# A mixture-of-experts and attention kernel: own staging for split weights, ranks behind logits, fetches ahead of the zero blocks, closer routing of the last sequence

### Which function is being tuned?

```python
x = x + 0.5 * ffn(layernorm(x))
x = x + attention(layernorm(x))      # causal, rotary positions, q/k/v/o projections
x = x + 0.5 * ffn(layernorm(x))

def ffn(x):
    xn = layernorm(x) * gamma + beta
    idx, combine = top-2 experts of softmax(xn @ Wg.T), their two shares
    y_e = gelu(xn @ W1[e] + b1[e]) @ W2[e] + b2[e]
    return x + sum over the two chosen experts of share * y_e
```

### What does the change do?

- Weight splitting: each of experts 3 to 6 gets a staging place of its own in tiles that attention uses later, expert 7 uses the first `wr` buffer ahead of expert 0, and the parts of experts 0 to 2 stay in `wr`, where the first three jobs use them without a load. The waits on all weight stores and on the bias store leave the front of the SP queue; the bias store goes behind the padding. A job from 3 to 7 waits for its own expert's store and for the bias store before its load.
- Front: the ranks of a batch come right behind its logits on TensorE, and the third batch's ranks ahead of the transposes of sequences 5 to 7 and of the bias products. The splits are put in other places of ScalarE's and VectorE's programs.
- The results of sequences 2 and 3 are fetched before the 64 zero blocks are written; VectorE takes four maxima ahead of `rotate(1)`.
- Step 7 of attention (the last sequence) does the routing of sequence 6 three to four steps earlier and its logits ahead of `uT1`; the job list's hooks move by four steps. The last sequence's hooks move from jobs 0 to 6 to jobs 0 to 4 of the second pass, its last `turn_u` and `divide` ahead of the pass, its scatter behind the return of job 0 instead of job 3.
- The final additions of sequences 3 and 6 move from VectorE to GpSimd.

The diff, cut to its core (of the two `end_attention` functions the first is ScalarE's and the second TensorE's; VectorE's moves likewise):

```diff
+POOLED = (3, 6)
...
+SPLITS = (3, 4, 5, 6, 7, 1, 2, 0)
+KEPT = 3
...
+def routing_at(t):
+
+    names = ("make_z", "turn_z", "logits", "choose", "rank", "number", "exp", "shares")
+    return dict(zip(names, (15, 18, 20, 21, 24, 25, 28, 30) if t < SEQS - 1 else (12, 14, 16, 17, 20, 21, 24, 30)))
...
+        routing = [("uT1", t), ("logits", last), ("q2T3", t), ("qT3", late), ("rank", last)]
+        if nxt == SEQS:
+            routing = [("logits", last), ("uT1", t), ("rank", last), ("q2T3", t)]
...
+        split_at = {3: kT[:, 0].rearrange("p h s -> p (h s)"), 4: kT[:, 1].rearrange("p h s -> p (h s)"),
+                    5: got[:].rearrange("p a i c d -> p (a i c d)").bitcast(F32R),
+                    6: qT[:].rearrange("p g s -> p (g s)"), 7: wr[:, 0, 0:4 * F].bitcast(F32R)}
+        split_at.update({e: wr[:, e, 0:4 * F].bitcast(F32R) for e in range(KEPT)})
...
-            for e in range(4):
+            for e in SPLITS[:4]:
                 load_raw(e)
-            for e in range(EXPERTS):
-                sp.wait_ge(w_lo_ready, e + 1)
-                sp.dma_start(wsplit[e, :, 0:4 * F], wr[:, e % 3, 0:4 * F]).then_inc(w_stored[e % 3], 16)
-                if e + 4 < EXPERTS:
-                    sp.wait_ge(b1_turned, e + 1)
-                    load_raw(e + 4)
-            sp.wait_ge(bias_ready, 1)
-            sp.dma_start(wsplit.rearrange("e p c -> p e c")[:, :, 4 * F:WROW], bias[:]).then_inc(bias_stored, 16)
-            sp.wait_ge(bias_stored, 16)
-            for k in range(3):
-                sp.wait_ge(w_stored[k], 16 * len(range(k, EXPERTS, 3)))
+            for n, e in enumerate(SPLITS):
+                sp.wait_ge(w_lo_ready, n + 1)
+                sp.dma_start(wsplit[e, :, 0:4 * F], split_at[e].bitcast(F32)).then_inc(w_stored[e], 16)
+                if n + 4 < EXPERTS:
+                    sp.wait_ge(b1_turned, n + 1)
+                    load_raw(SPLITS[n + 4])
+
+            def store_bias():
+                sp.wait_ge(bias_ready, 1)
+                sp.dma_start(wsplit.rearrange("e p c -> p e c")[:, :, 4 * F:WROW], bias[:]).then_inc(bias_stored, 16)
...
                 def weights(j):
+                    if f == 0 and j < KEPT:
+                        return
+                    if f == 0 and j < EXPERTS:
+                        sp.wait_ge(w_stored[j], 16)
+                        sp.wait_ge(bias_stored, 16)
...
                     pad_rows()
+                    store_bias()
                     sp.wait_ge(scattered[0], scatters_done(0, 0))
...
             ffn(0)
+            for s in range(2, 4):
+                fetch(0, s, JOBS)
             blank_blocks()
-            for s in range(2, SEQS):
+            for s in range(4, SEQS):
                 fetch(0, s, JOBS)
...
                 return_rows(JOBS + j)
-                if j == 1:
+                if j == 0:
                     res_scale(SEQS - 1)
                     make_res(SEQS - 1)
-                if j == 3:
                     scatter(1, SEQS - 1)
+            for s in POOLED:
+                results = got_of(1, s)
+                pool.wait_ge(gathered_again[s], 16)
+                pool.wait_ge(shares_ready, len(BATCHES) + s + 1)
+                link(pool.tensor_tensor(results, results, share[:, 1, s, :, :, None]
+                                        .broadcast_to([P, TILES, CHOICES, D]), ALU.mult))
+                link(pool.tensor_tensor(X[:, s], X[:, s], results[:, :, 0], ALU.add))
+                pool.tensor_tensor(X[:, s], X[:, s], results[:, :, 1], ALU.add).then_inc(combined_too, 1)
...
             def end_attention(j, c):
 
                 s = SEQS - 1
-                if (j, c) == (1, 1):
+                if (j, c) == (0, 0):
                     take("aT", s, (aoT, misc()))
-                if (j, c) == (2, 2):
+                if (j, c) == (0, 3):
                     make_z(1, s)
-                if (j, c) == (3, 0):
+                if (j, c) == (1, 1):
                     take_z(s)
-                if (j, c) == (5, 1):
+                if (j, c) == (3, 1):
                     exp_gates(len(BATCHES) + s, (s,))
...
             front_take_z(4)
-            weights_hi(0)
             exp_gates(0, BATCHES[0])
+            for e in SPLITS[:4]:
+                weights_hi(e)
+            exp_gates(1, BATCHES[1])
+            weights_hi(SPLITS[4])
+            exp_gates(2, BATCHES[2])
             for s in range(5, SEQS):
                 make_z(0, s)
                 front_take_z(s)
-                weights_hi(s - 4) if s < 7 else None
-            exp_gates(1, BATCHES[1])
+            for e in SPLITS[5:]:
+                weights_hi(e)
+            exp_gates(3, BATCHES[3])
             act.wait_ge(res_scaled, 1)
             for s in range(SEQS):
                 front_res(s)
...
             front(2)
-            weights_lo(0)
+            for e in SPLITS[:2]:
+                weights_lo(e)
             make_shares(0, 0, BATCHES[0])
-            weights_lo(1)
+            for e in SPLITS[2:4]:
+                weights_lo(e)
             make_shares(1, 0, BATCHES[1])
+            weights_lo(SPLITS[4])
+            make_shares(2, 0, BATCHES[2])
             front(3)
...
+            take_maxes(0, range(4))
             rotate(1)
+            take_maxes(0, range(4, NMAX))
             stack(1, True)
-            take_maxes(0, range(NMAX))
             stack(1, False)
...
             def up(M):
                 J, c = divmod(M, CHUNKS)
                 if c == 0:
-                    pe.wait_ge(w_loaded[J % 3], 16 * (J // 3 + 1))
+                    if J < KEPT:
+                        pe.wait_ge(w_lo_ready, EXPERTS)
+                    else:
+                        pe.wait_ge(w_loaded[J % 3], 16 * (J // 3))
...
             def end_attention(j, c):
 
                 s = SEQS - 1
+                if (j, c) == (0, 0):
+                    turn_o(s)
                 if (j, c) == (0, 1):
-                    turn_u(s, 3)
-                if (j, c) == (1, 0):
-                    turn_o(s)
+                    project_o(s)
+                if (j, c) == (1, 1):
+                    turn_z(s)
                 if (j, c) == (1, 2):
-                    project_o(s)
-                if (j, c) == (2, 3):
-                    turn_z(s)
-                if (j, c) == (3, 1):
                     make_logits(s)
-                if (j, c) == (4, 1):
+                if (j, c) == (2, 1):
                     make_ranks(s)
...
-            front_tokens(range(5))
-            front_make_logits(4)
+            front_z(0)
+            front_z(1)
+            front_make_logits(0)
+            front_z(2)
+            front_make_logits(1)
             pe.wait_ge(consts_cast, 1)
             front_ranks(BATCHES[0])
+            front_z(3)
+            front_make_logits(2)
+            front_z(4)
+            front_make_logits(3)
             front_ranks(BATCHES[1])
+            front_make_logits(4)
+            front_ranks(BATCHES[2])
+            for e in SPLITS[:4]:
+                turn_b1(e)
             for s in range(5, SEQS):
                 front_z(s)
                 front_make_logits(s)
-            for e in range(2):
-                turn_b1(e)
-            front_ranks(BATCHES[2])
-            for e in range(2, 4):
-                turn_b1(e)
             front_ranks(BATCHES[3])
```

More of the change, by code:

```diff
@@ L120, in misc_order @@
         late = 1 if t == 0 else -1
-        for name, s in (("uT0", t), ("nT", nx2), ("q2T2", t), ("qT2", late), ("qkv0", nx2), ("qkv1", nx2),
-                        ("zT", last), ("uT1", t), ("logits", last), ("q2T3", t), ("qT3", late),
-                        ("rank", last)):
+        routing = [("uT1", t), ("logits", last), ("q2T3", t), ("qT3", late), ("rank", last)]
+        if nxt == SEQS:
+            routing = [("logits", last), ("uT1", t), ("rank", last), ("q2T3", t)]
+        for name, s in [("uT0", t), ("nT", nx2), ("q2T2", t), ("qT2", late), ("qkv0", nx2), ("qkv1", nx2),
+                        ("zT", last)] + routing:
             if 0 <= s < SEQS:
@@ L251, in build @@
         arrived = probs[:].rearrange("p a h s -> p (a h) s")
+        split_at = {3: kT[:, 0].rearrange("p h s -> p (h s)"), 4: kT[:, 1].rearrange("p h s -> p (h s)"),
+                    5: got[:].rearrange("p a i c d -> p (a i c d)").bitcast(F32R),
+                    6: qT[:].rearrange("p g s -> p (g s)"), 7: wr[:, 0, 0:4 * F].bitcast(F32R)}
+        split_at.update({e: wr[:, e, 0:4 * F].bitcast(F32R) for e in range(KEPT)})
         def w1_f(e):
-            return arrived[:, 2 * (e % 4)]
+            return arrived[:, 2 * (SPLITS.index(e) % 4)]
         def w2_f(e):
-            return arrived[:, 2 * (e % 4) + 1]
+            return arrived[:, 2 * (SPLITS.index(e) % 4) + 1]
         const_loaded = sem("const_loaded")
@@ L272, in build @@
         bias_stored = sem("bias_stored")
-        w_stored = [sem(f"w_stored{k}") for k in range(3)]
+        w_stored = [sem(f"w_stored{e}") for e in range(EXPERTS)]
```

(110 more changed lines are left out.)

11 lines of the change are left out of this document (3 added, 8 removed).

### Where does the old version spend its time?

How to read it: one execution, slowest core, us unless ns; L and a number is a source line. 1 busy time by engine, 2 the same in 40 slices (tenths; PEclk the granted TensorE clock), 3 DMA queues, 4 the chain that set the end, 5 groups by cost and what they waited for, 6 DMA issues and landing times.

```text
span 1147.1 us, 15872 instructions
## 1 busy us (share of the span) xinstructions
PE 850.4 (74%) x5185; PEld 590.8 (52%) x5215; DVE 644.9 (56%) x1710; ACT 558.1 (49%) x995; POOL 417.2 (36%) x451
## 2 busy tenths in 40 slices
PE   4052049989966888878788797887989857699980
PEld 4052038867753445545455555555555546488860
DVE  4324137767645666575574656746464227377765
ACT  4036037756641425545444455454554636377750
POOL 4737706656560000022230132211212215656761
PEclk9999999989995989998898999999999979799995
DMA  5117857756598000001010000000000044367735
GB/s 165 54 48 232 252 173 249 241 184 211 182 367 310 4 1 19 1 6 34 1 37 1 2 19 1 20 1 2 19 1 20 8 159 162 127 223 230 261 102 197
DMA packets 54120, 124.00 MB, mean 108 GB/s; under 512 B 11291, under 2 KB 24496, under 8 KB 47126
## 3 DMA queue, kind: packets, MB, share of 16 engines
q1 hardware_dynamic: 38000, 103.40, 26.9%
q0 software_dynamic: 9984, 16.96, 4.7%
q10 hardware_dynamic: 6054, 2.63, 0.8%
HBM read 75.81 MB, written 50.79 MB: 110 GB/s over the span
## 4 chain that ended last, share of the span: by engine, by line
PE 56%; DVE 14%; issue 8%; ACT 7%; SPq 5%; DMA 5%; POOL 4%; ACTq 1%; another core or an unknown queue 0%; POOLq 0%; DVEq 0%
PE psum L1313 9%; PE psum L1495 8%; PE psum L1519 7%; PE psum L1507 6%; DVE negmax L1157 4%; SPq L406 4%; PE psum L1372 3%; PE psum L1373 3%; PE psum L1374 3%; POOL xbuf L525 3%; PE psum L1386 3%; PE psum L1387 3%; PE psum L1388 3%; PE psum L1510 2%; PE psum L1497 2%
## 5 line engine op out<-in xcount | busy, mean ns | idle before, releaser
L1157 DVE TENSOR_REDUCE negmax<-psum 128x1 f32<-128x384 f32 (+3 forms) x352 | 213.5, 638 | 194.4 <-PE psum L1497 135.7
L717 ACT ACTIVATE probs<-psum 128x1024 f32<-128x1024 f32 (+3 forms) x256 | 176.8, 704 | 152.4 <-PE psum L1510 152.1
L534 POOL DMA_INDIRECT ybuf<-yb,goes x184 | 196.7, 1069 | 147.9 <-DVE yb L1065 96.7
L1495 PE MATMUL psum<-kT,qT 128*128 128x512 f32 (+1 forms) x352 | 163.3, 503 | 43.0 <-DVE negmax L1157 42.2
L1060 DVE TENSOR_TENSOR h_lo<-h,h_hi 128x512 fp32r<-128x512 f32 x184 | 126.5, 698 | 69.3 <-ACT h L734 67.6
L1507 PE MATMUL psum<-q2T,kT 128*128 128x256 f32 (+3 forms) x512 | 149.8, 378 | 4.9 <-ACT probs L717 4.1
L734 ACT ACTIVATE h<-psum,wr 128x512 f32<-128x512 f32 x184 | 126.3, 687 | 41.7 <-PE psum L1374 41.2
L525 POOL DMA_INDIRECT xbuf<-z,pos x64 | 62.9, 983 | 147.7 <-DVE pos L965 130.3
L1519 PE MATMUL psum<-probs,v 128*32 128x512 f32 (+3 forms) x1024 | 105.0, 484 | 11.2 <-ACT yT L710 9.7
L1313 PE MATMUL psum<-ident,aug 128*128 128x128 f32 x320 | 55.8, 301 | 62.5 <-ACT aug L642 35.7
L1495 PEld LDWEIGHTS psum<-kT,qT 128*128 128x128 f32 x352 | 73.9, 210 | 52.6 <-DVE negmax L1157 51.4
(11 more groups left out here) (174 smaller groups left out, 1425.0 us busy)
## 6 DMA issues: line engine op xcount, KB each, us to landing
wr<-wsplit SPq DMA_DIRECT2D x46, 1026.5 KB, 5.7
xbuf<-blank SPq DMA_DIRECT2D x74, 260.0 KB, 4.7
xg<-xbuf SPq DMA_DIRECT2D x46, 260.0 KB, 4.9
wsplit<-wr SPq DMA_DIRECT2D x8, 1024.0 KB, 7.3
got<-ybuf SPq DMA_DIRECT2D x10, 512.0 KB, 4.7
probs<-L_ffn_W SPq DMA_DIRECT2D x16, 256.0 KB, 6.5
ybuf<-yb,goes POOLq DMA_INDIRECT x184
X<-L_attn_x SPq DMA_DIRECT2D x8, 256.0 KB, 4.8
```

Of the source, the lines that this page charges most:

```text
L534: pool.indirect_dma_start(ybuf[f], bass.IndirectOffsetOnAxis(ap=goes[:, J % IDS, i:i + 1], axis=0), yb[:, J % YB, i], None, bounds_check=T ...
L717: act.activation(probs[:, j % 2, 2 * pair:2 * pair + 2, 0:n], psum[:, b:b + 2, 0:n], ACT.Exp, scale=SCALE).then_inc(exp_done, 1)
L1157: dve.tensor_reduce(negmax[:, tile, h0:h0 + len(heads)], src, AX_X, ALU.max, negate=True)\
L1495: mm(o, qT[:, g, tile * P:(tile + 1) * P], kT[:, s % 2, heads[0]:heads[-1] + 1, 0:cols], start=True, stop=False)
```

### How long did it take before?

| | |
|---|---|
| median of 3 runs | 1153.17 us (1148.04 to 1155.58) |
| profiled execution, its own time | 1149.29 us |
| its span in the trace | 1147.1 us |
| busy TensorE / VectorE / ScalarE / GpSimd | 850.4 / 644.9 / 558.1 / 417.2 us |
| TensorE busy in 110 to 155 us | 1.87 of 45 us |
| TensorE busy in 330 to 375 us | 26.18 of 45 us |
| TensorE busy in 980 to 1000 us | 9.46 of 20 us |
| TensorE busy in 1000 to 1090 us | 90.00 of 90 us |
| TensorE busy in 1120 to 1147 us | 0.00 of 27 us |

### What was expected?

Four idle stretches of TensorE were taken as the bound: front, attention's start, second pass's first seven jobs, tail. 31 + 8 + 27 + 3 = 69 of 1153 gave 1084; 3 for stalls made it 1087 us, range 1069 to 1108.

### What happened to the run time?

The kernel now needs 5.4% less time.

The changed kernel takes 1091.22 us (median of 4 runs, 1087.26 to 1092.28) against 1152.65 for the kernel before (median of 4 runs), a ratio of 0.9464 with a 95% interval of 0.9425 to 0.9504. The span of the profiled execution is 1089.1, 58.0 shorter than before.

A forecast was written before the change was run, and what follows sets the result against it.

The forecast's parts named there:

- The front: Up to TensorE's first job: with the queue's waits gone and ranks earlier, it starts at about 124 us, 31 earlier.
- Attention's start: VectorE's wait of 5.3 for the fetch behind the zero blocks goes; with four early maxima, 8 us gained.
- The second pass: Its first seven jobs: start about 5 earlier, seven unhindered jobs take 47, so the eighth job comes 27 us earlier.
- the closer hooks: Last sequence's hooks two jobs closer: its scatter lands before 973 us, so seven jobs at some 6.8 each run unhindered.
- The earlier routing of sequence 6: Before the second pass: moves its start by about 5 us, to 926.
- The tail: Final additions: two sequences fewer save VectorE 4.6 us; GpSimd may end later, so 3 taken as saved.
- The feared way to a slower time: Raw-weight loads hold the front at 155, hooks halt 27, fetches and tail cost 12: about 1165 us; slower by over 1%: 0.02.
- stalls: Whole kernel: denser hooks and fuller DMA queues add 3 us to the forecast time.

### Why was the prediction right, and where its steps were off?

It forecast 1087 us and 1091 was measured. The direction and the main cause were right; that the sum came so close is luck, because errors of its steps cancelled.

**The main cause is the front.** The first job's rows reach TensorE 39.8 us earlier, at 115.32 instead of 155.15 us: two thirds of the 58.0 by which the span became shorter. Two chains had to move, and both did. GpSimd's scatters had waited 16.4 for positions whose ranks stood behind other TensorE work; now they land at 112.6 instead of 136.4. The weight stores, the bias store and the padding on SyncE's queue had ended behind them, at about 152; now they are done before the scatters, at about 106. With only the early ranks in the old kernel, the scatters landed at 117.6 but the job started at 141.5, behind bias store and padding, 13.7 earlier. With only the third batch's ranks put back to their late place in the changed kernel, it started at 131.7, 16.3 later than with all of the change. Late ranks hold up both chains: in that kernel VectorE waited 30.6 for them ahead of its first split, which started at 68.7 instead of 38.5, and padding and last scatter ended together, at about 126. The early ranks by themselves thus give 13.7 of the 39.8. The other 26.2 came with the rest of the front's change (the staging, the waits that went, the places of splits and bias products); no run takes these apart. So of the shortening ahead of the first pass neither part can be called the cause alone.

**The front's size was low: 31 forecast, 39.8 measured.** The forecast took only the visible wait of 16.4 off the scatters and 4 for the load. The scatters' last instruction came 21 earlier: besides the wait of 16.4, which went, the first scatter came 5.4 earlier (at 22.1), since ranks of the earlier batches also stand closer to their logits. The last scatter landed 2.7 sooner after its instruction, and the load took 2.8.

**Attention's start was low: 8 forecast, 12.1 measured.** The forecast took the wait of 5.3 for the fetch as most of what the zero blocks cost, and added a little for the early maxima. That step was wrong: the wait is only what was left after VectorE's own delay. With the fetches put back behind the zero blocks, and the early maxima kept, VectorE waited 13.7, and its first addition came 55.4 after the first zero block, as before the change (55.2). So without the early fetch the maxima bring this addition nothing. With both, TensorE's first scores came 6.8 sooner after the first job (194.7 instead of 201.5), and the addition 5.3 sooner after the scores. What the early fetch brings without the maxima no run shows.

**Then attention took 5.3 longer, which lies within what one program varies.** From the first addition to sequence 5's output projection, three executions whose programs agree over this stretch took 461 to 478 us. Windows of these stretches, first of the kernel with late ranks, then of the changed kernel, then of the one with all additions on VectorE (window, us, busy of PE, PEld, DVE, ACT and POOL with counts, granted clock, DMA share, GB/s):

```profile
332.76:793.54 460.78, 385.83 (x2764) 234.04 (x2763) 284.15 (x754) 223.55 (x406) 86.42 (x105) 0.94 0.12 42
```

```profile
316.08:787.03 470.95, 398.78 (x2764) 240.04 (x2763) 284.81 (x754) 223.66 (x406) 86.48 (x105) 0.91 0.12 41
```

```profile
315.19:792.77 477.58, 406.12 (x2764) 243.65 (x2761) 284.79 (x754) 223.74 (x406) 86.54 (x105) 0.90 0.12 41
```

VectorE, ScalarE and GpSimd did the same work in the same busy time, and TensorE's busy time followed its granted clock. The kernel before had 0.93 over the same stretch and took 465.6, the changed kernel 0.91 and 471.0. A difference of 5 us in attention between two single traces can therefore not be put down to the change. What sets the clock's pattern in an execution stays open.

**The second pass was high: 27 forecast from the routing and the closer hooks, 14.1 measured.** The step that failed is the price of the jobs with hooks: the forecast put seven jobs at the undisturbed 6.8 each, 47 to the eighth job's rows, which made the closer hooks worth 22. The trace before already denied that: with the hooks spread over them, the first six jobs took 49.7 (931.04 to 980.70), 8.3 each. Closer hooks took away the wait for the last sequence's rows, but squeezed the same routing into fewer jobs: the six jobs took 53.4. With the hooks put back at their old places they took 49.6, and the eighth job's rows came 69.95 after the first's, with them close 59.85. Of the 3.8 that the six jobs lost, 2.7 is idle time of TensorE (most of it before the transposes of the last sequence's normalised rows, 3.57 instead of 1.32), and 1.0 is busy time, for steps of the routing that come behind these jobs with old hooks. So the hooks are worth 10.1 between these two, and 9.1 against the kernel before. The earlier routing of sequence 6 gave 2.9 of the 5 that were forecast: from its output projection to the first job's rows it took 37.1 to 37.6 in the five traces with the new routing, and 40.2 and 40.5 in the two with the old. The last 2.1 of the 14.1 came behind the eighth job's rows, where TensorE's busy time fell by as much (113.3 to 111.3) at a granted clock of 0.96 instead of 0.94; no run ties that to the change.

**The tail had the wrong sign: 3 saved forecast, 2.8 lost measured.** From its second sequence to the end, VectorE took 16.4 for seven sequences before and 19.2 for five after. While GpSimd added (1069.8 to 1078.9), a group of four additions on VectorE took 4.95 instead of 1.15, and one of three 3.03 instead of 0.88. With all additions on VectorE again, seven sequences took 16.4 and no group was slow. The Trainium skill, "SBUF — State Buffer", section "Who interferes with whom", says that a VectorE instruction with two inputs in SBUF contends with a GpSimd instruction that reads SBUF, and calls the contention an exclusive lock. The traces agree: these additions read the fetched rows and X, GpSimd reads both too, and 24 of them lost 7.5 us (14.48 against 24/32 of 9.37, or 7.0); the longest single addition lasted 1.99 us, where 0.34 is usual, about as long as one of GpSimd's multiplications (1.89 and 1.94).

The feared way to a slower time, loads of raw weights that hold the front and a halt of three at each of nine hooks, didn't come about: the front moved in full and the close hooks cost TensorE 3.8 more up to the seventh job (53.4 against 49.6).

The sum of the steps in the traces: 39.8 + 12.1 - 5.3 + 2.9 + 9.1 + 2.1 - 2.8 = 57.9, against the forecast's 69 less 3 for stalls; by the medians 61.4 were gained. The errors were +8.8 and +4.1 on one side, and 5.3 of attention, 12.9 of the second pass and 5.8 of the tail on the other.

### What carries over to other kernels?

A wait in a trace is not what its cause costs: when the work ahead of the waiting engine gets faster, the wait can grow, as the 5.3 grew to 13.7. When two chains end near each other, price both to their ends, and look for what stands ahead of both, as the late ranks did here ahead of scatters and splits. A stretch with hooks has its price in the trace, here 8.3 a job and not 6.8; and work given to GpSimd beside VectorE's two-input operations was no help here.

### What did the hardware show that was not expected?

- VectorE and GpSimd, adding float32 rows in SBUF at the same time: 24 VectorE additions took 14.48 us instead of 7.0, while GpSimd took 9.1 for two sequences. Together they ended 2.8 later than VectorE alone with all of it.
- One program for attention ran at a mean granted clock of 0.90 to 0.94 in different executions, and the same stretch took 461 to 478 us.
